# Last step of a ternary weight quantisation moved from VectorE to accumulating DMAs on GpSimd's queue

## The chip, the cores and the metric

The kernel runs on one core of one Trainium2 chip. The metric is the device time of one execution in microseconds (us), of which the median over several runs is compared. All times below are in us unless marked ns.

## The reference, cut to what matters

One transformer block with adaptive layer norm. Input `x` is 2 x 512 x 256 in float32. A modulation vector per batch gives shifts, scales and gates. Attention over 512 rows comes first, then a feed-forward part whose weights are quantised to three values:

```python
def ternary_quant(w_fp32, g=64):
    w = w_fp32.astype(jnp.bfloat16)
    w_g = w.reshape(-1, g)
    scale = jnp.clip(jnp.mean(jnp.abs(w_g), axis=-1, keepdims=True), 1e-08, None)
    q = jnp.clip(jnp.round(w_g / scale), -1, 1)
    w_hat = (q * scale).reshape(w.shape)
    return w + jax.lax.stop_gradient(w_hat - w)

gu = einsum('bsd,hd->bsh', x, ternary_quant(w_gate_up))     # w_gate_up 2048 x 256
gate, up = split(gu, 2)
h = silu(gate) * up
out = einsum('bsh,dh->bsd', rms_norm(h), ternary_quant(w_proj))   # w_proj 256 x 1024
```

What is returned is not `w_hat` but `w + (w_hat - w)`, with a rounding to bfloat16 after the difference and another after the sum. The sum is the step that the change moves.

## The kernel before, in words

**Weights.** The two weight matrices are cut into six chunks of 128 x 1024. Chunk k is the k-th in the order `QORDER`: chunks 0 to 3 are of `w_gate_up`, 4 and 5 of `w_proj`. For each chunk ScalarE casts the loaded values to bfloat16 (`cast`, L569), group sums of magnitudes are made, and VectorE then runs `quantise(k, step)` (L935) with steps 0 to 6: group scale, its inverse, the ratio rounded to int16 (L958), the clip to -1 and 1 (L961), ratio times scale into the tile `diff` (L966), minus the weight (L968), plus the weight (L970). Each step waits for the step before it by a semaphore; the last one, step 6, raises `s_diff`. `diff` has three slots (`NDIFF`), and `wq` keeps the bfloat16 weights.

**From `diff` to TensorE.** SyncE's queue waits for `s_diff` and issues a transposing DMA from `diff` to `wTb` (`transpose_w`, L349), which has two slots. ScalarE copies each transposed chunk in two halves, `w_t(k, 0)` and `w_t(k, 1)`, into `wguT` (L595) or `wprT` (L599) and raises `s_wT`. TensorE waits for `s_wT` at three places: ahead of `hidden("gate", 0)` for chunks 0 and 1, ahead of `hidden("gate", 4)` for chunks 2 and 3, and ahead of `output(0)` for chunks 4 and 5.

**Feed-forward.** There are 16 steps u, each a `gate` and an `up` product of four matmuls on 512 columns (L1385). ScalarE makes `silu(u)` from the gate's bank (L606), VectorE multiplies the up bank by it (`product`, L976), ScalarE squares that product (`square`, L618) and copies it rounded (`product_hi`, L624), VectorE keeps the remainder (`product_lo`, L982), and GpSimd adds the squares up (`accumulate(u)`, L452; `sq` has three slots). `squares(b)` on TensorE (L1394) sums them over partitions, and eight `output(n)` of 32 matmuls each (L1405) follow; VectorE scales and adds them, SyncE stores them.

**Order.** Nothing is scheduled at run time. Each of the five engines has a list of calls written out by hand, and runs them strictly in that order: whatever waits for a semaphore holds back all that stands behind it on its engine. The eight PSUM banks are shared by a fixed table (`_ORDER`): `take` makes TensorE wait for the reader of a bank's previous use. So `squares(0)` uses bank 1, whose previous use is `up(9)`, and waits for `product_lo(9)`. The order of GpSimd around the change is its list in L455 to L496: `add_bias` (L431), `inverse_deviation2` (L435, L436), `input_lo` (L446), `accumulate` (L452), `rms_of` (L442). ScalarE's list around the projection's chunks is `w_t(4, 0)`, `square(9)`, `product_hi(8)`, `w_t(4, 1)`, `silu(11)`, `product_hi(9)`, and later `silu(14)`, `w_t(5, 0)`, `w_t(5, 1)`. Around chunk 3 it is `product_hi(1)`, `w_t(3, 0)`, `w_t(3, 1)`, `square(2)`, `silu(3)`.

Of the kernel before, what the change touches and what calls it, by code (L numbers as in the profile page):

```python
# [55 lines left out]

SUMS = -1
ACT_SUMS = [3, 4]
RATIO_STEPS = 6
NDIFF = 3  # L60
QORDER = [0, 2, 1, 3, 4, 5]

# [30 lines left out]
def build(nc, x_d, wqkv_d, bqkv_d, wout_d, bout_d, wgu_d, wpr_d, c_d, wmod_d, out_d):  # L93
    ctx = ExitStack()
    with ctx:
# [5 lines left out]
        def sem(name):  # L101
            return ctx.enter_context(nc.semaphore(name))
# [157 lines left out]
        s_scaleB = sem("s_scaleB")  # L260
        s_diff = sem("s_diff")
        s_wT = sem("s_wT")
        d_wT = [sem(f"d_wT{k}") for k in range(NCH)]
        s_sg = sem("s_sg")
        s_g = sem("s_g")
# [39 lines left out]
        @block.sync  # L305
        def _(sp):
            x_v = x_d.rearrange("b (p i) d -> b p (i d)", p=P)
            wmod_v = wmod_d.rearrange("(p k) n -> p k n", p=P)
            wqkv_v = wqkv_d.rearrange("(m p j) d -> p m j d", m=3, p=P)
            gu_v = wgu_d.rearrange("(c t p) d -> c p t d", p=P, t=CT)  # L310
            pr_v = wpr_d.rearrange("(o p) h -> o p h", p=P)
            out_v = out_d.rearrange("b (p i) d -> b p (i d)", p=P)

            def load_x(b, half):
                i = TB // 2 * half
                sp.dma_start(x[:, b * TB + i:b * TB + i + 2, :].rearrange("p i d -> p (i d)"),
                             x_v[b, :, i * D:(i + 2) * D]).then_inc(d_x[2 * b + half], 16)

            def load_modulation(part):
                a, z_ = ((0, 2), (2, 3), (3, 6))[part]  # L320
                sp.dma_start(wmod[:, :, a * D:z_ * D], wmod_v[:, :, a * D:z_ * D])                  .then_inc((d_modA, d_modG, d_modB)[part], 16)

            def load_c():
                sp.dma_start(crow[:, :], c_d).then_inc(d_c, 16)

            def load_query_key():
                for m in (1, 0):
                    sp.dma_start(wqkv[:, m, :, 0:D], wqkv_v[:, m, :, :]).then_inc(d_wqk, 16)

            def load_value():  # L330
                sp.dma_start(wqkv[:, 2, :, 0:D], wqkv_v[:, 2, :, :]).then_inc(d_wv, 16)

            def load_out():
                sp.dma_start(wout[:, :, :], wout_d.rearrange("(o p) d -> p o d", p=P)).then_inc(d_wout, 16)

            def load_w(k):
                c = QORDER[k]
                if k >= STAGE:
                    sp.wait_ge(s_cast, k - STAGE + 1)
                if c < GU_CHUNKS:  # L340
                    sp.dma_start(raw[:, k % STAGE, :].rearrange("p (t d) -> p t d", t=CT), gu_v[c]).then_inc(d_w[k], 16)
                else:
                    sp.dma_start(raw[:, k % STAGE, :], pr_v[c - GU_CHUNKS]).then_inc(d_w[k], 16)

            def transpose_w(k):
                sp.wait_ge(s_diff, k + 1)
                if k >= 2:
                    sp.wait_ge(s_wT, 2 * (k - 2) + 2)
                sp.dma_start_transpose(wTb[:, k % 2, :, :], diff[:, k % NDIFF, :]).then_inc(d_wT[k], 16)  # L349

            def broadcast(src, ready, dram, stored, dst, landed):
                sp.wait_ge(ready, 1)
                sp.dma_start(dram.rearrange("r p -> p r"),
                             src[:, :, :].rearrange("p b o -> p (b o)"), allow_slow_non_contiguous=True).then_inc(stored, 16)
                sp.wait_ge(stored, 16)
                sp.dma_start(dst[:, :, :].rearrange("p b d -> p (b d)"),
                             dram.rearrange("r p -> (r p)").partition_broadcast(P)).then_inc(landed, 16)

            def spread_bias():
                broadcast(gcb, s_gcb, gcb_d, d_gcbs, gcbB, d_gcb)  # L360

            def spread_gate():
                broadcast(gbc, s_gbc, gb_d, d_gbs, gbB, d_gb)

            def store(n, count):
                sp.wait_ge(s_out, n + count)
                b, i = n // TB, n % TB
                sp.dma_start(out_v[b, :, i * D:(i + count) * D],
                             x[:, n:n + count, :].rearrange("p i d -> p (i d)")).then_inc(d_out, 16)

            load_c()
            load_x(0, 0)
            load_x(0, 1)
            load_out()
            load_modulation(1)
            load_query_key()
            load_value()
            load_x(1, 0)
            load_w(0)
            load_x(1, 1)  # L380
            load_w(1)
            load_w(2)
            load_w(3)
            load_w(4)
            load_w(5)
            load_modulation(2)
            spread_bias()
            transpose_w(0)
            transpose_w(1)
            transpose_w(2)  # L390
            transpose_w(3)
            spread_gate()
            transpose_w(4)
            transpose_w(5)
            store(0, 2)
            store(2, 2)
            store(4, 2)
            store(6, 2)
            sp.wait_ge(d_out, 16 * 4)
# [3 lines left out]
        def _(pool):  # L403
# [24 lines left out]
            def add_bias(n):  # L428
                pool.wait_ge(d_gcb, 16)
                pool.wait_ge(s_z, n + 1)  # L430
                pool.tensor_tensor(x[:, n, :], x[:, n, :], gcbB[:, n // TB, :], ALU.add).then_inc(s_xb, 1)  # L431

            def inverse_deviation2(n):
# [2 lines left out]
                pool.tensor_tensor(rstd2[:, n:n + 1], ve2[:, n:n + 1], nhalf[:, n:n + 1],  # L436
                                   ALU.pow).then_inc(s_rstd2, 1)

            def rms_of(b):
                t = slice(b * TB, b * TB + TB)  # L440
                pool.wait_ge(s_msq, b + 1)
                pool.tensor_tensor(rms[:, t], msq[:, t], nhalf[:, t], ALU.pow).then_inc(s_rms, 1)  # L442
# [17 lines left out]
            rstd_of(3)  # L460
            input_lo(1, 0)
            input_lo(1, 1)
            add_bias(0)
            add_bias(1)
            add_bias(2)
            add_bias(3)
            add_bias(4)
            inverse_deviation2(0)
            inverse_deviation2(1)
            add_bias(5)  # L470
            inverse_deviation2(2)
            inverse_deviation2(3)
            input_lo(2, 0)
            input_lo(2, 1)
            inverse_deviation2(4)
            add_bias(6)
            inverse_deviation2(5)
            add_bias(7)
            accumulate(1)
# [2 lines left out]
            inverse_deviation2(7)  # L482
            accumulate(3)
            accumulate(4)
            accumulate(5)
            accumulate(6)
            accumulate(7)
            accumulate(9)
            accumulate(10)
            accumulate(11)  # L490
            accumulate(12)
# [253 lines left out]
        def _(dve):  # L745
# [189 lines left out]
            def quantise(k, step):  # L935
# [16 lines left out]
                if step == 0:  # L952
                    ins = dve.tensor_scalar(gscale[:, c, :], gsum[:, c, :], 1.0 / GROUP, MIN_SCALE,
                                            ALU.mult, ALU.max)
                elif step == 1:
                    ins = dve.reciprocal(ginv[:, c, :], gscale[:, c, :])
                elif step == 2:
                    ins = dve.scalar_tensor_tensor(groups(q), groups(wq[:, c, :]), 1.0 / SPLIT,  # L958
                                                   each_of(ginv, c), ALU.mult, ALU.mult)
                elif step == 3:  # L960
                    ins = dve.tensor_scalar(q, q, 1.0, -1.0, ALU.min, ALU.max)  # L961
                elif step == 4:
                    dve.wait_ge(s_scaleB, k + 1)
                    if k >= NDIFF:
                        dve.wait_ge(d_wT[k - NDIFF], 16)
                    ins = dve.tensor_tensor(diff[:, k % NDIFF, :], q, scaleB[:, k % 2, :], ALU.mult)  # L966
                elif step == 5:
                    ins = dve.tensor_tensor(diff[:, k % NDIFF, :], diff[:, k % NDIFF, :], wq[:, c, :], ALU.subtract)  # L968
                else:
                    ins = dve.tensor_tensor(diff[:, k % NDIFF, :], diff[:, k % NDIFF, :], wq[:, c, :], ALU.add)  # L970
                ins.then_inc(s_ratio[k % 2] if step < RATIO_STEPS else s_diff, 1)

            def product(u):
# [78 lines left out]
            inverse_sum(0)  # L1052
            inverse_sum(1)
            values(4)
            quantise(0, 6)
            quantise(1, 4)
            t_lo(1, 0)
            quantise(2, 0)
# [12 lines left out]
            quantise(2, 4)  # L1071
            values(6)
            residual(1)
            quantise(1, 6)
            mean2_of(0)
            stats2_of(1)
            inverse_sum(3)
# [20 lines left out]
            quantise(3, 2)  # L1098
            inverse_sum(5)
            row_maximum(7)  # L1100
            quantise(2, 6)
            inverse_sum(6)
            residual(4)
            quantise(3, 3)
# [11 lines left out]
            quantise(4, 3)  # L1116
            product(0)
            mean2_of(5)
            quantise(3, 6)
            quantise(5, 0)  # L1120
            residual(6)
            quantise(4, 4)
# [26 lines left out]
            quantise(5, 3)  # L1149
            product(6)  # L1150
            product_lo(4)
            quantise(4, 6)
            product(7)
            product_lo(5)
            product(8)
# [5 lines left out]
            product_lo(8)  # L1161
            product(10)
            product_lo(9)
            quantise(5, 6)
            product(11)
            product(12)
            mean_squares(0)
# [379 lines left out]
```

## Time and profile before

| what | value |
|---|---|
| median of 3 runs | 113.81 us (113.69 to 114.15) |
| the profiled execution's own time | 113.97 us |
| its span in the trace | 112.2 us |
| busy: TensorE, weight loads, VectorE, ScalarE, GpSimd | 106.5, 92.3, 92.3, 75.6, 49.2 us |
| granted clock of TensorE | 1.00 over the whole span |

The span is the stretch between the first and the last instruction that the profiler saw; the 1.8 us between it and the execution's own time lie around it. PE is TensorE's matmuls, PEld its weight loads, DVE VectorE, ACT ScalarE, POOL GpSimd, SP SyncE; a q behind a name (SPq) is the engine's queue that issues DMAs. Instructions that issue a DMA are not counted as busy.

### The profile page before, as it was taken

Reading aid. Unit: us, or ns where it says so; the run is one execution under the profiler, and the core shown is the slowest. Engines: PE = TensorE matmul, PEld = TensorE weight load, DVE = VectorE, ACT = ScalarE, POOL = GpSimd, SP = SyncE. Lnnn points to the kernel's source line nnn. Section 1 sums busy time; section 2 is a strip of 40 time slices with the busy share of each in tenths; the row PEclk is TensorE's granted clock in tenths of the full one; section 3 lists DMA queues with packets and bytes.
Section 4 is the critical chain, followed back from the end, with each engine's and each line's share of the span. In section 5 each row is a group of like instructions: output and inputs, shape, how many; then the busy total and the mean of one; then the engine's idle time right before and its main releaser. Section 6 shows DMA issues by size and latency. Waiting matters only on the chain.

```text
span 112.2 us, 2059 instructions
## 1 busy us (share of the span) xinstructions
PE 106.5 (95%) x636; PEld 92.3 (82%) x636; DVE 92.3 (82%) x243; ACT 75.6 (67%) x184; POOL 49.2 (44%) x64
## 2 busy tenths in 40 slices
PE   5969999999999999999999999999999999999970
PEld 5958996998887798888888888788888889999970
DVE  0078899999989999989999999999989766558551
ACT  1402769989989696868898899669999698300000
POOL 4033069007249100562099677535964819643000
PEclk9999999999999999999999999999999999999999
DMA  3899999700132200500090050002400500002222
GB/s 43 312 363 368 358 357 367 271 3 0 31 71 55 38 0 0 94 0 0 3 99 0 7 88 3 0 0 100 92 4 0 94 0 0 6 0 94 94 94 94
DMA packets 13158, 10.10 MB, mean 90 GB/s; under 512 B 7766, under 2 KB 11100, under 8 KB 13148
## 3 DMA queue, kind: packets, MB, share of 16 engines
q1 hardware_dynamic: 12868, 9.45, 30.1%
q10 hardware_dynamic: 280, 0.53, 1.9%
q8 instruction: 5, 0.08, 0.3%
q14 instruction: 5, 0.04, 0.3%
HBM read 7.35 MB, written 1.05 MB: 75 GB/s over the span
## 4 chain that ended last, share of the span: by engine, by line
PE 95%; issue 1%; DVE 1%; POOL 0%; POOLq 0%
PE bank L1385 27%; PE bank L1337 15%; PE bank L1405 14%; PE bank L1372 12%; PE bank L1295 5%; PE bank L1211 5%; PE bank L1236 3%; PE bank L1363 3%; PE bank L1248 2%; PE bank L1313 2%; PE bank L1265 2%; PE bank L1394 1%; PE bank L1324 1%; PE bank L1303 1%; PE bank L1275 1%
## 5 line engine op out<-in xcount | busy, mean ns | idle before, releaser
L1385 PE MATMUL bank<-hhi,wguT 128*128 128x512 f32 x64 | 26.0, 406 | 0.0
L1385 PE MATMUL bank<-hlo,wguT 128*128 128x512 f32 x64 | 25.2, 395 | 0.0
L452 POOL TENSOR_TENSOR acc<-acc,sq 128x512 f32<-128x512 f32 x14 | 19.6, 1403 | 12.0 <-ACT sq L618 11.6
L1405 PE MATMUL bank<-wprT,ghi 128*128 128x256 f32 x64 | 15.5, 284 | 0.0
L1405 PE MATMUL bank<-wprT,glo 128*128 128x256 f32 x64 | 15.4, 283 | 0.0
L446 POOL TENSOR_TENSOR hlo<-h,hhi 128x512 fp32r<-128x512 f32 x6 | 7.8, 1304 | 16.7 <-ACT hhi L531 11.5
L1372 PE MATMUL bank<-V,PT 128*128 128x256 f32 x64 | 14.8, 379 | 0.0
L1385 PEld LDWEIGHTS bank<-hhi,wguT 128*128 128x128 f32 x64 | 12.0, 188 | 2.9 <-issue 0.2
L1385 PEld LDWEIGHTS bank<-hlo,wguT 128*128 128x128 f32 x64 | 12.0, 188 | 2.6
L982 DVE TENSOR_TENSOR glo<-bank,ghi 128x512 fp32r<-128x512 f32 x16 | 10.8, 683 | 3.2 <-ACT ghi L624 3.2
L1372 PEld LDWEIGHTS bank<-V,PT 128*128 128x128 f32 x64 | 11.8, 190 | 1.5
L1405 PEld LDWEIGHTS bank<-wprT,glo 128*128 128x128 f32 x64 | 12.3, 192 | 0.0
L1405 PEld LDWEIGHTS bank<-wprT,ghi 128*128 128x128 f32 x64 | 12.3, 192 | 0.0
L976 DVE TENSOR_TENSOR bank<-bank,sg 128x512 f32<-128x512 f32 x16 | 10.8, 689 | 1.2 <-PE bank L1385 1.2
L606 ACT ACTIVATE sg<-bank 128x512 f32<-128x512 f32 x16 | 9.8, 612 | 2.7 <-PE bank L1385 1.4
L624 ACT ACTIVATE ghi<-bank 128x512 fp32r<-128x512 f32 x16 | 9.9, 616 | 0.0
L618 ACT ACTIVATE sq<-bank 128x512 f32<-128x512 f32 x14 | 8.5, 609 | 1.9 <-DVE bank L976 1.9
L431 POOL TENSOR_TENSOR x<-x,gcbB_sb 128x256 f32<-128x256 f32 x8 | 6.9, 878 | 3.8 <-DMA gcbB_sb<-gcb_scratch 3.8
L579 ACT ACTIVATE absw<-wq 128x64 bf16<-128x64 bf16 x32 | 7.7, 246 | 0.0
L435 POOL TENSOR_SCALAR ve<-mv 128x1 f32<-128x1 f32 x8 | 2.6, 329 | 11.2 <-DVE mv L922 11.1
L997 DVE SCALAR_TENSOR_TENSOR y<-bank,rms,gbB_sb 128x256 f32<-128x256 f32 x8 | 3.9, 482 | 4.3 <-PE bank L1405 2.6
L526 ACT ACTIVATE h<-bank,modc 128x512 f32<-128x512 f32 x8 | 6.1, 776 | 1.9 <-PE bank L1236 1.9
(131 smaller groups left out, 249.3 us busy)
## 6 DMA issues: line engine op xcount, KB each, us to landing
raw<-in_L_ffn_w_gate_up SPq DMA_DIRECT2D x4, 512.0 KB, 8.3
x<-in_L_attn_hidden_states SPq DMA_DIRECT2D x4, 256.0 KB, 5.5
raw<-in_L_ffn_w_proj SPq DMA_DIRECT2D x2, 512.0 KB, 5.3
out<-x SPq DMA_DIRECT2D x4, 256.0 KB, 2.0
wqkv<-in_L_attn_w_qkv SPq DMA_DIRECT2D x3, 256.0 KB, 5.8
wmod<-in_L_wmod SPq DMA_DIRECT2D x1, 768.0 KB, 12.7
wmod<-in_L_wmod ACTq DMA_DIRECT2D x1, 512.0 KB, 5.2
wout<-in_L_attn_w_out SPq DMA_DIRECT2D x1, 256.0 KB, 5.2
```

Of the source, the lines that this page charges most:

```text
L446: pool.tensor_tensor(hlo[:, dc, use % B, :], h32[:, dc, :], hhi[:, dc, use % B, :].bitcast(F32), ALU.subtract).then_inc(s_lo[use], 1)
L452: pool.tensor_tensor(acc[:, b, :], acc[:, b, :], sq[:, u % NSQ, :], ALU.add).then_inc(s_acc, 1)
L579: ins = act.activation(absw[:, cols_g], wq[:, c, cols_g], ACT.Abs, accum_out=gsum[:, c, g:g + 1])
L606: act.activation(sg[:, u % 2, :], ps[:, :], ACT.Silu).then_inc(s_sg, 1)
L618: act.activation(dst, ps[:, :], ACT.Square).then_inc(s_sq, 1)
L624: act.activation(ghi[b][:, c * CT + t, :], ps[:, :], ACT.Copy).then_inc(s_ghi, 1)
L976: dve.tensor_tensor(ps[:, :], ps[:, :], sg[:, u % 2, :], ALU.mult).then_inc(s_g, 1)
L982: dve.tensor_tensor(glo[b][:, c * CT + t, :], ps[:, :], ghi[b][:, c * CT + t, :].bitcast(F32), ALU.subtract).then_inc(s_glo, 1)
L1337: ins = pe.matmul(out, a[h], b[g], start=(k == h == g == 0), stop=(h == 1 and k == steps - 1))
L1372: ins = pe.matmul(ps[:, 0:D], PT[:, n % 2, k * P:(k + 1) * P], V[:, b * TB + k, :], start=(k == 0), stop=(k == TB - 1))
L1385: ins = pe.matmul(ps[:, :], wguT[:, c + (0 if name == "gate" else PR_CHUNKS), dc, t, :], half[:, dc, b, :], start=(dc == 0 and h == 0), st ...
L1405: ins = pe.matmul(ps[:, 0:D], half[b][:, ht, i * P:(i + 1) * P], wprT[:, ht, :], start=(ht == 0 and h == 0), stop=(ht == HT - 1 and h == 1))
```

## The change

The sum leaves VectorE. `quantise` ends with step 5 (minus the weight), which now raises `s_diff`. A new function `add_w(k)` on GpSimd waits for it and issues a DMA that adds `wq` onto `diff` in place; its completion raises one of six new semaphores, and `transpose_w(k)` waits for that one. Six calls of `add_w` are put into GpSimd's list, and six calls of `quantise(k, 6)` leave VectorE's list; all else keeps its order.

```diff
-RATIO_STEPS = 6
+RATIO_STEPS = 5
...
+        d_add = [sem(f"d_add{k}") for k in range(NCH)]
...
             def transpose_w(k):
-                sp.wait_ge(s_diff, k + 1)
+                sp.wait_ge(d_add[k], 16)
                 if k >= 2:
                     sp.wait_ge(s_wT, 2 * (k - 2) + 2)
...
+            def add_w(k):
+                pool.wait_ge(s_diff, k + 1)
+                pool.dma_start(diff[:, k % NDIFF, :], wq[:, QORDER[k], :], accum_op=ALU.add).then_inc(d_add[k], 16)
+
...
             input_lo(1, 1)
+            add_w(0)
             add_bias(0)
...
             add_bias(4)
+            add_w(1)
             inverse_deviation2(0)
...
             inverse_deviation2(3)
+            add_w(2)
             input_lo(2, 0)
...
             add_bias(6)
+            add_w(3)
             inverse_deviation2(5)
...
             accumulate(4)
+            add_w(4)
             accumulate(5)
...
             accumulate(9)
+            add_w(5)
             accumulate(10)
...
-                elif step == 5:
+                else:
                     ins = dve.tensor_tensor(diff[:, k % NDIFF, :], diff[:, k % NDIFF, :], wq[:, c, :], ALU.subtract)
-                else:
-                    ins = dve.tensor_tensor(diff[:, k % NDIFF, :], diff[:, k % NDIFF, :], wq[:, c, :], ALU.add)
...
-            quantise(0, 6)
...
-            quantise(1, 6)
...
-            quantise(2, 6)
...
-            quantise(3, 6)
...
-            quantise(4, 6)
...
-            quantise(5, 6)
```

## Rows read from the trace of the kernel before

**Rows 1.** The page's chain of work that ended last, its share by engine

```profile
PE 95%; issue 1%; DVE 1%; POOL 0%; POOLq 0%
```

**Rows 2.** Waits of PE: waited for, us in total, times, longest

```profile
PE bank L1211 <- POOL nhalf L406: 1.2, 1, 1.2
PE bank L1248 <- issue: 1.0, 1, 1.0
```

**Rows 3.** Tile diff: ns min/median/max, first and last start, DMA to landing

```profile
L968 DVE TENSOR_TENSOR diff<-diff,wq x6: 678/683/693, 31.8 to 83.5; 128x1024 bf16<-128x1024 bf16 x6
L970 DVE TENSOR_TENSOR diff<-diff,wq x6: 650/683/885, 33.5 to 86.2; 128x1024 bf16<-128x1024 bf16 x6
...
DMA to landing us min/median/max: 3.1/3.1/4.5
```

**Rows 4.** Timeline of SP's queue: start, us, the transposes of chunks 3, 4, 5

```profile
63.18 1.23 SPq L349 DMA_TRANSPOSE wTb<-diff  x1
...
78.89 1.24 SPq L349 DMA_TRANSPOSE wTb<-diff  x1
...
86.94 1.23 SPq L349 DMA_TRANSPOSE wTb<-diff  x1
```

**Rows 5.** Timeline of ACT: start, us; transposed chunks copied, and two steps between them

```profile
44.19 1.15 ACT L595 ACTIVATE wguT<-wTb 128x512 fp32r<-128x512 bf16 x2
...
60.19 0.62 ACT L595 ACTIVATE wguT<-wTb 128x512 fp32r<-128x512 bf16 x1
...
66.36 1.15 ACT L595 ACTIVATE wguT<-wTb 128x512 fp32r<-128x512 bf16 x2
...
82.45 0.67 ACT L599 ACTIVATE wprT<-wTb 128x512 fp32r<-128x512 bf16 x1
82.96 0.64 ACT L618 ACTIVATE sq<-bank 128x512 f32<-128x512 f32 x1
...
84.92 0.67 ACT L624 ACTIVATE ghi<-bank 128x512 fp32r<-128x512 f32 x1
...
90.24 1.14 ACT L599 ACTIVATE wprT<-wTb 128x512 fp32r<-128x512 bf16 x2
```

**Rows 6.** Timeline of PEld: first weight loads of gate(4), squares(0), output(0)

```profile
67.95 0.19 PEld L1385 LDWEIGHTS bank<-hhi,wguT 128*128 128x128 f32 x1
...
86.56 1.09 PEld L1394 LDWEIGHTS bank<-ones,acc 128*128 128x128 f32 x8
...
92.12 0.19 PEld L1405 LDWEIGHTS bank<-wprT,ghi 128*128 128x128 f32 x1
```

**Rows 7.** Timeline of DVE: steps 5 and 6 of chunk 3, product_lo(9)

```profile
60.32 0.69 DVE L968 TENSOR_TENSOR diff<-diff,wq 128x1024 bf16<-128x1024 bf16 x1
...
62.50 0.65 DVE L970 TENSOR_TENSOR diff<-diff,wq 128x1024 bf16<-128x1024 bf16 x1
...
85.62 0.69 DVE L982 TENSOR_TENSOR glo<-bank,ghi 128x512 fp32r<-128x512 f32 x1 [0.19 <-ACT ghi L624]
```

**Rows 8.** Timeline of POOL: start, us, what stands ahead of or behind each add_w

```profile
32.41 4.40 POOL L431 TENSOR_TENSOR x<-x,gcbB_sb 128x256 f32<-128x256 f32 x5 [3.80 <-DMA gcbB_sb<-gcb_scratch]
...
50.47 0.57 POOL L436 TENSOR_TENSOR rstd<-ve,nhalf 128x1 f32<-128x1 f32 x1
...
60.80 0.81 POOL L431 TENSOR_TENSOR x<-x,gcbB_sb 128x256 f32<-128x256 f32 x1
...
65.54 2.19 POOL L452 TENSOR_TENSOR acc<-acc,sq 128x512 f32<-128x512 f32 x1 [0.72 <-ACT sq L618]
...
77.02 5.76 POOL L452 TENSOR_TENSOR acc<-acc,sq 128x512 f32<-128x512 f32 x4 [3.22 <-ACT sq L618]
...
86.75 1.30 POOL L452 TENSOR_TENSOR acc<-acc,sq 128x512 f32<-128x512 f32 x1 [1.43 <-ACT sq L618]
```

**Rows 9.** DMA issues: out<-in, engine, count, KB each, us from issue to landing

```profile
out<-x SPq DMA_DIRECT2D x4, 256.0 KB, 2.0
...
gcb_scratch<-gcb SPq DMA_DIRECT2D x1, 2.0 KB, 8.4
```

## The prediction

> **What bounds the kernel now.** I read the chain of work that ended last first: 95% of it is TensorE, 1% VectorE [rows 1]. The waits of TensorE come next: it waits for GpSimd's first constants and once for an issue, 2.2 us in all at the start, and for nothing afterwards [rows 2]. The granted clock is 1.00 throughout, so there is no clock to win back. TensorE is therefore the bound, and VectorE, busy in 82% of the span, is not waited for. Work taken from VectorE can end nothing earlier. What the change can do is make a transposed chunk late, and the tightest views are the timelines around the three places where TensorE waits for one.
>
> **What is removed.** Six additions on VectorE, at 683 ns the median [rows 3]; successive instructions start about 0.6 us apart, so VectorE gains some 3.6 us. None of it is on the path: 0 us. They are hidden by TensorE's full row, and if that cover were gone they would be worth at most these 3.6 us.
>
> **What is added.** Six DMAs on GpSimd, six semaphores, and a longer path for each chunk: step 5 ends, GpSimd reaches add_w in its list, the DMA lands, then SyncE's transpose (3.1 us to landing), then two copies on ScalarE. Let L be the time from the issue of an accumulating DMA to its landing. No row shows one. The same tile, read by the transposing DMA, lands after 3.1 us and once after 4.5 [rows 3], with an issue of 1.23 us [rows 4]; a plain store of a 256 KB tile lands after 2.0 [rows 9]. I bound L by 1.6 from below (a store that writes to HBM takes 2.0, and here the target is the SBUF) and 4.5 from above, and take 3.1: it is the nearest row, same tile, same bytes, SBUF to SBUF, and the read of the target that an accumulate adds to a copy speaks for more than the store's 2.0.
>
> The Trainium skill, "DMA: Bandwidth & Descriptors", section "Anatomy of one DMA — SWDGE (gpsimd) path", gives 2.0 us plus bytes over 436 GB/s for a DMA from GpSimd; an estimate by that page is 2.6 us for 256 KB, and the sum below would then be 2.2 us in place of 3.8. No row here shows such a DMA, and the sum goes by the rows.
>
> Now chunk by chunk. I give a semaphore 0.05 us on ScalarE and 0.1 ahead of a weight load, both by choice.
>
> Chunks 0, 1, 2: hidden. GpSimd is free for add_w(1) after five add_bias, at 36.81; with add_w(0) ahead of them holding it for as long as the transpose's issue holds SP, at 38.0 [rows 4, 8]. Then 38.0 + 3.1 + 3.1 = 44.2, and ScalarE does not start on chunk 0 before 44.19 nor on chunk 1 before 45.3 [rows 5]. Chunk 0's step 5 ends 31.8 + 0.7 = 32.5 [rows 3] and lands through both DMAs by 38.7. For chunk 2, GpSimd is free at 51.04 [rows 8]; 51.04 + 3.1 + 4.5 (the slow transpose) = 58.6, ahead of the 60.19 at which it is copied [rows 5]. Cost 0; their cover lasts to L of about 4.5 for chunks 1 and 2. The hold of GpSimd for the issue (0.3 to 1.3 us) delays add_bias and inverse_deviation2, which VectorE reads some 3 us later or more: 0 too.
>
> Chunk 3: step 5 ends at 61.01 [rows 7], but GpSimd ends add_bias(6) at 60.80 + 0.81 = 61.61 [rows 8], so the DMA starts then and the transpose at 61.61 + L, against 63.18 before [rows 4], where VectorE's step 6 had ended at 63.15 [rows 7]. Before: 63.18 + 3.1 = 66.28, copies 66.36 to 67.51 [rows 5], gate(4)'s first load 67.95 [rows 6], 0.34 spare after the 0.1. After: 61.61 + L + 3.1 + 0.05 + 1.15 + 0.1 = 66.01 + L against 67.95, that is L - 1.94. With L = 3.1: **+1.2 us**. ScalarE's silu(3) moves by 1.5 with it, and up(4), which needs its bank, comes 0.9 us after gate(4): just in time.
>
> From here all times of before are meant as moved by that stall, for GpSimd's, ScalarE's and TensorE's rows alike.
>
> Chunk 4: add_w(4) stands behind accumulate(4), which ends at 77.02 + 1.44 = 78.46, rounded 78.4 [rows 8], while the transpose used to start at 78.89 [rows 4]. It lands at 78.4 + L + 3.1 = 81.5 + L, which is 84.6, and ScalarE, which came to w_t(4, 0) at 82.45 [rows 5], stands for 2.2 us with square(9), product_hi(8), silu(11) and product_hi(9) behind it. TensorE doesn't use chunk 4 yet, but squares(0) takes the bank of up(9), whose reader product_lo(9) waits for product_hi(9). That one ends 84.92 + 0.67 - 82.45 = 3.14 after w_t(4, 0) starts; with 0.05, product_lo's 0.69 [rows 7], 0.05 and 0.1: 85.5 + L against the load at 86.56 [rows 6], L - 1.04. With L = 3.1: **+2.1 us**.
>
> Chunk 5: add_w(5) stands behind accumulate(9), which waits for square(9), itself behind the late w_t(4, 0). Start of w_t(4, 0) 81.55 + L, square(9) ends 0.51 + 0.64 later [rows 5], accumulate 0.05 + 1.30 [rows 8]: issue at 84.05 + L = 87.15, later than before's step 6. Transpose at 90.25, landed 93.35, copies 1.14 [rows 5]: 94.6 with the semaphores. The load of output(0), 92.12 [rows 6], has moved by the 2.1 to 94.2. **+0.5 us** (L - 2.6). The squares behind, accumulate and rms move as TensorE does.
>
> **Sum**, for the L of 3.1: 1.2 + 2.1 + 0.5 = 3.8 us on 113.97, and about 3 L - 5.6 in general while all three are late. 3.7 to 3.8 on the median of 113.81 (0.16 below the profiled one) gives **117.6 us**. At L = 2.0 the sum is 0.1 + 1.0 + 0 = 1.1 (114.9); at 4.5 it is 7.9 (121.7).
>
> **The rivals.**
>
> (a) Not slower. The DMA lands so fast that the detour fits: chunk 4 is the place that decides, as it is late first. Its price is L - 1.04, so it vanishes at L = 1.0 and is within 0.5% up to 1.6. For it: in chunks 3 and 4 GpSimd issues 1.6 and 0.5 us ahead of the moment at which VectorE's addition let the transpose go [rows 4, 7, 8]. Against it: not one 256 KB DMA in the trace lands in under 2.0 [rows 9]. Then 113.8 us. The order of the lists leaves no way to a real gain, as TensorE has no wait to give back [rows 2].
>
> (b) VectorE and GpSimd get into each other's way while the DMA is being issued. The rows show GpSimd's accumulate at 2.19 us where 1.30 is usual [rows 8], beside a busy VectorE. If each issue is drawn out by such 0.9 us, L is 4.0 and the sum 6.4: 120.2 us. Against it: most accumulates are near their usual length (5.76 for four). The Trainium skill, "SBUF — State Buffer", section "Who interferes with whom", says that a DMA from GpSimd's queue can be stalled by a VectorE instruction in a 2-port mode, as its descriptors are written through a port the two share; by that rule the trace agrees in that GpSimd work stretches beside VectorE's (2.19 for 1.30), and no run yet shows it for a DMA.
>
> (c) The accumulate moves its bytes in small pieces or at a much lower rate than a copy. The 2 KB write of single elements takes 8.4 us to land [rows 9], so shape can cost far more than bytes. With L = 6 the sum is 12.4, and chunks 1 and 2 begin to be late too: 126 us or more. Against it: the rows of `diff` and `wq` are 2 KB in one piece.
>
> (d) L lies between the store and the transpose, 1.6 to 2.6: mostly chunk 4 is late. 0.6 to 2.2 us, 114.4 to 116.0.
>
> **How the numbers follow.** My forecast (L 2.6 to 4.0, 116.0 to 120.2) has 0.53, (b) 0.13, (c) 0.10, (d) 0.16, (a) 0.08. About 0.5%, or 0.57 us, can be told from no change. Of (a), 0.02 is faster and 0.06 within 0.5%; slower is all the rest, 0.92. The range leaves out (a), the fastest part of (d), and (c): from L of 1.8 (114.6) to L of 4.5 (121.8).
>
> **What would show it.** In the profile after: six DMAs from POOL's queue, the transpose starting L after the ends named above; TensorE waiting ahead of gate(4) (1.2), squares(0) (2.1) and output(0) (0.5) for ScalarE or VectorE; ScalarE idle ahead of w_t(3, 0), w_t(4, 0) and w_t(5, 0), ended by the transposing DMA; VectorE 4.4 us less busy in 6 fewer instructions. The prediction is wrong if L is off 3.1 by more than one, if a wait shows at chunks 0 to 2, or if ScalarE's wait at w_t(4, 0) doesn't come through to squares(0).

## The result, and the profile after

The changed kernel takes 119.56 us, the median of four executions (118.9 to 120.33), against 113.78 before (four executions, where 113.81 was the median of three): 5.8 us more, a ratio of 1.0497 with a 95% interval of 1.0469 to 1.0525. It is slower, as forecast, and lies inside the range (114.6 to 121.8), 2.0 us above the forecast of 117.6. The profiled execution is the slowest of the four: 120.33 us, with a span of 118.5. Here and below a ratio leaves out executions over 1.5% above the fastest of their kernel, while a median keeps them.

The page of the kernel after, its head and its chain of work that ended last by engine. In the three slice lines each digit is a fortieth of the span, here 3 us:

```profile
span 118.5 us, 2059 instructions
...
PE   6979999999999999999999979999966999999980
...
PEclk9999999999999999999999999999996569999997
...
PE 72%; DMA 11%; POOL 6%; ACT 4%; issue 3%; DVE 1%; ACTq 0%; POOLq 0%
```

TensorE was 95% of the chain [rows 1] and is 72%; DMAs, which had no part in it, are 11%. And TensorE's granted clock, 1.00 throughout before, falls in slices 31 to 33. VectorE has the 6 instructions fewer (243 to 237), but its busy time fell by 2.1 us (92.3 to 90.2), not by the 4.4 that the prediction named as a sign; TensorE's time does not hang on it.

Of the waits of all engines, the four that answer to the steps of the prediction (us in total, times, longest):

```profile
PEld bank L1397 <- DVE glo L991: 2.5, 1, 2.5
...
ACT wprT L610 <- DMA wTb<-diff: 2.6, 1, 2.6
...
ACT wguT L606 <- DMA wTb<-diff: 1.6, 1, 1.6
...
PEld bank L1388 <- ACT wguT L606: 1.3, 1, 1.3
```

TensorE, which waited for nothing after its start [rows 2], waits 1.3 us ahead of gate(4) for the copies of chunk 3, and 2.5 us ahead of squares(0) for product_lo(9). Behind both stands ScalarE, held by the transposing DMA for 1.6 and 2.6 us.

GpSimd's timeline, the DMAs of chunks 3, 4 and 5, and the DMA issues with the time from issue to landing:

```profile
61.25 0.92 POOL L442 DMA_DIRECT2D diff<-wq  x1
...
79.53 0.95 POOL L442 DMA_DIRECT2D diff<-wq  x1 [0.30 <-POOL acc L457]
...
88.88 0.88 POOL L442 DMA_DIRECT2D diff<-wq  x1 [0.30 <-POOL acc L457]
```

```profile
diff<-wq POOLq DMA_DIRECT2D x6, 256.0 KB, 3.4
```

The issue holds GpSimd for 0.9 us and the data have landed 3.4 us after its start (3.3 to 3.5 over the six). ScalarE's timeline at the copies of chunks 3, 4 and 5, as in rows 5:

```profile
67.75 1.15 ACT L606 ACTIVATE wguT<-wTb 128x512 fp32r<-128x512 bf16 x2 [1.62 <-DMA wTb<-diff]
...
86.05 0.63 ACT L610 ACTIVATE wprT<-wTb 128x512 fp32r<-128x512 bf16 x1 [2.56 <-DMA wTb<-diff]
...
95.95 1.14 ACT L610 ACTIVATE wprT<-wTb 128x512 fp32r<-128x512 bf16 x2
```

And TensorE's weight loads at the three places, as in rows 6:

```profile
68.96 0.19 PEld L1388 LDWEIGHTS bank<-hhi,wguT 128*128 128x128 f32 x1 [1.35 <-ACT wguT L606]
...
89.92 1.78 PEld L1397 LDWEIGHTS bank<-ones,acc 128*128 128x128 f32 x8 [2.49 <-DVE glo L991]
...
98.50 0.19 PEld L1408 LDWEIGHTS bank<-wprT,ghi 128*128 128x128 f32 x1
```

Set against 67.95, 86.56 and 92.12 [rows 6], they are 1.0, 3.4 and 6.4 us late. This execution began 0.3 us faster, in the initial loads, so gate(4) cost 1.3; squares(0) added 2.35; and from there to output(0) another 3.0 came on top, while no engine waited for a DMA there: chunk 5 was copied by 97.1, ahead of the load at 98.50. What filled that stretch shows in the busy time by window (PE, PEld, DVE, ACT, POOL, then the granted clock, DMA share, GB/s):

```profile
68.90:86.20 17.30, 17.24 (x78) 13.85 (x79) 14.79 (x26) 13.14 (x26) 10.30 (x11) 1.00 0.24 47
86.20:89.90 3.70, 1.68 (x8) 1.00 (x6) 2.02 (x4) 3.70 (x8) 2.16 (x2) 1.00 0.00 0
89.90:91.80 1.90, 1.87 (x9) 1.88 (x9) 1.17 (x2) 1.90 (x5) 1.47 (x2) 0.51 0.80 138
91.80:98.90 7.10, 7.10 (x22) 5.64 (x23) 3.29 (x6) 3.79 (x9) 2.25 (x2) 0.65 0.20 37
```

TensorE's weight loads stood still for 2.5 us and its matmuls for 2.0 (the row of 86.20 to 89.90); the matmuls came back at a granted clock of 0.51, the 1.2 GHz level, and stayed low for part of the next 7 us. The same work from squares(0) to output(0) took 5.56 us before and 8.58 here. That is the 3.0, and 1.3 + 2.35 + 3.0 - 0.3 gives the 6.4 us between the two profiled executions (120.33 and 113.97).

### The profile page after: what moved, and what is told of

Read it like the earlier page. It is cut to its first block, busy times and chain, and to the rows that moved or that the text cites. A ratio compares the mean times of both kernels' runs of the same rounds, so it can differ in the third digit from the quotient of the medians.

```text
span 118.5 us, 2059 instructions
## 1 busy us (share of the span) xinstructions
PE 110.2 (93%) x636; PEld 94.6 (80%) x636; DVE 90.2 (76%) x237; ACT 75.6 (64%) x184; POOL 53.6 (45%) x70
## 4 chain that ended last, share of the span: by engine, by line
PE 72%; DMA 11%; POOL 6%; ACT 4%; issue 3%; DVE 1%; ACTq 0%; POOLq 0%
PE bank L1340 14%; PE bank L1408 13%; PE bank L1388 12%; PE bank L1375 7%; DMA diff<-wq 6%; DMA wTb<-diff 5%; PE bank L1298 5%; PE bank L1214 4%; PE bank L1239 3%; PE bank L1366 3%; PE bank L1397 2%; POOL hlo L451 2%; PE bank L1251 2%; PE bank L1316 2%; PE bank L1268 1%
## 5 line engine op out<-in xcount | busy, mean ns | idle before, releaser
L1388 PE MATMUL bank<-hhi,wguT 128*128 128x512 f32 x64 | 27.5, 430 | 0.9 <-ACT wguT L606 0.9
L1388 PE MATMUL bank<-hlo,wguT 128*128 128x512 f32 x64 | 26.5, 415 | 0.0
L457 POOL TENSOR_TENSOR acc<-acc,sq 128x512 f32<-128x512 f32 x14 | 19.1, 1362 | 16.5 <-ACT sq L629 16.1
L1388 PEld LDWEIGHTS bank<-hhi,wguT 128*128 128x128 f32 x64 | 13.0, 203 | 4.6 <-ACT wguT L606 1.3
L1388 PEld LDWEIGHTS bank<-hlo,wguT 128*128 128x128 f32 x64 | 12.9, 201 | 2.9
L442 POOL DMA_DIRECT2D diff<-wq x6 | 5.6, 940 | 4.8 <-DVE diff L979 4.2
L969 DVE SCALAR_TENSOR_TENSOR quant<-wq,ginv 128x1024 int16<-128x1024 bf16 x6 | 7.3, 1218 | 0.0
```

Of the source, the lines that this page charges most:

```text
L457: pool.tensor_tensor(acc[:, b, :], acc[:, b, :], sq[:, u % NSQ, :], ALU.add).then_inc(s_acc, 1)
L1388: ins = pe.matmul(ps[:, :], wguT[:, c + (0 if name == "gate" else PR_CHUNKS), dc, t, :], half[:, dc, b, :], start=(dc == 0 and h == 0), st ...
```

## The experiments

Unless said otherwise, each is the kernel before with the functions of the change (`add_w` and the new wait in `transpose_w`), and a list that names the chunks that go by DMA; the others keep VectorE's step 6. The code is cut to the lines that differ. Medians are set against the kernel before on the same chip (113.92 to 113.96). Runs c012 to c5 ask which chunk pays.

```diff
+BY_DMA = [0, 1, 2]      # c012;  [3]: c3;  [4]: c4;  [5]: c5
...
             def transpose_w(k):
-                sp.wait_ge(s_diff, k + 1)
+                if k in BY_DMA:
+                    sp.wait_ge(d_add[k], 16)
+                else:
+                    sp.wait_ge(s_diff, k + 1)
```

**Chunks 0, 1 and 2 alone.** 

> Chunks 0, 1 and 2 are summed by DMAs on GpSimd's queue, chunks 3, 4 and 5 by VectorE as before. Late chunks (theory): the detour of 3.4 us is covered in these chunks, no wait of TensorE, within 0.3 us of before. Contention and hold (rival): each DMA costs about a sixth of the 5.8 us, so about 2.9 us slower.

Measured 113.83 us, ratio 0.9984 (0.9957 to 1.0011). Three of the six DMAs, with their holds of GpSimd and their bytes, cost nothing: their cover held, and a cost that every DMA brings is out.

**Chunk 3 alone.** 

> Only chunk 3 by DMA. Late chunks: gate(4) waits, 66.01 + 3.35 - 67.95 = 1.4 us slower, about 115.2, and the clock stays at 1.00, since the wait is short. Contention and hold: about 1 us. Here the two lie close; the wait's place tells them apart: one wait ahead of gate(4) under the theory, none of that size under the rival.

Measured 115.18 us, 1.3 more, ratio 1.0105 (1.0078 to 1.0132). The wait is where it should be; TensorE's weight loads of this kernel:

```profile
69.25 0.19 PEld L1405 LDWEIGHTS bank<-hhi,wguT 128*128 128x128 f32 x1 [1.40 <-ACT wguT L613]
```

The mean clock of its executions is 0.994 to 1.00, as in those of before.

**Chunk 4 alone.** 

> Only chunk 4 by DMA. Late chunks: ScalarE waits some 2.5 us at w_t(4, 0) and TensorE 2.4 us at squares(0), then chunk 5 comes from VectorE in time or up to 0.5 us late: 2.4 to 2.9 us slower at full clock. If the lowered clock follows the wait at squares(0), up to 3 us more in the executions where it falls, and none in others. Contention and hold: about 1 us.

Measured 117.85 us, 3.9 more, ratio 1.0369 (1.0314 to 1.0424). The weight loads of this kernel, then two windows of it (columns as above):

```profile
89.02 0.97 PEld L1414 LDWEIGHTS bank<-ones,acc 128*128 128x128 f32 x8 [2.60 <-DVE glo L1002]
```

```profile
86.30:90.00 3.70, 1.54 (x12) 1.10 (x10) 3.02 (x5) 3.45 (x7) 1.87 (x2) 1.00 0.00 0
90.00:93.50 3.50, 3.50 (x10) 2.76 (x10) 2.12 (x5) 1.57 (x3) 1.97 (x2) 0.51 0.40 75
```

squares(0) is 89.02 - 86.56 = 2.5 us late, and output(0) 3.9 (96.00 against 92.12): 2.5 is the wait, 1.4 the half clock after it. All four executions had a lowered mean clock (0.968 to 0.985). One DMA of six thus costs alone two thirds of what all six cost, by way of ScalarE, VectorE and one PSUM bank, at a point where TensorE needs nothing of that chunk.

**Chunk 5 alone.** 

> Only chunk 5 by DMA. Late chunks: accumulate(9) is no longer late and the DMA starts at about 85.4, lands at 88.7, the transpose at 91.8, copies end 93.0: output(0) is 1.0 us late, 1.0 us slower. Contention and hold: about 1 us as well; the place of the wait tells them apart (output(0)).

Measured 115.10 us, 1.2 more, ratio 1.0106 (1.0072 to 1.0139). GpSimd's timeline and the weight loads, in an execution of 115.65 us:

```profile
86.05 1.07 POOL L449 DMA_DIRECT2D diff<-wq  x1 [0.31 <-POOL acc L464]
```

```profile
93.85 0.19 PEld L1425 LDWEIGHTS bank<-wprT,ghi 128*128 128x128 f32 x1 [1.39 <-ACT wprT L617]
```

The wait falls at output(0), as expected; the DMA started at 86.05 in this execution, later than the 85.4 expected. The clock held (0.994 to 1.00). The four groups of chunks sum to 6.3 us, where all six cost 5.3 to 5.8: the parts are not quite additive.

**DMAs that nobody waits for.** VectorE keeps all six sums.

```diff
+            def add_w(k):
+                pool.wait_ge(s_ratio[k % 2], RATIO_STEPS * (k // 2 + 1))
+                if k == 0:
+                    pool.wait_ge(s_spare, 1)
+                if k % 2:
+                    ins = pool.dma_start(spare[:, 3 + k // 2, :], wq[:, QORDER[k], :])
+                else:
+                    ins = pool.dma_start(spare[:, k // 2, :], wq[:, QORDER[k], :], accum_op=ALU.add)
+                ins.then_inc(d_add[k], 16)
...
             rstd_of(3)
+            pool.memset(spare[:, 0:3, :], 0.0).then_inc(s_spare, 1)
```

> VectorE makes all six sums as before, and GpSimd besides issues six DMAs of the same 256 KB from wq to a spare tile at the places of the change, of which nothing waits: chunks 0, 2, 4 accumulating, 1, 3, 5 plain copies. Late chunks (theory): within 0.3 us of before, since only the wait for the landing costs. Contention and hold (rival): some 3 us or more slower. The landings also price the accumulate against a plain copy of the same queue: if the third stream of bytes costs, the plain ones land 0.5 to 0.7 us sooner than 3.4 us.

Measured 115.92 us, ratio 1.0174 (1.0156 to 1.0192): 2.0 us more, where the theory said nothing. The trace shows two causes, and both come from how this experiment was built. GpSimd's timeline has the memset that I added, and VectorE's the work beside it, which took 0.64 us before:

```profile
19.22 2.65 POOL L476 MEMSET spare<- 128x3072 bf16 x1
```

```profile
20.48 1.87 DVE L815 TENSOR_SCALAR z<-x,mv,rstd 128x256 f32<-128x256 f32 x2
```

A clip of VectorE at 26.29 took another 1.41 us in place of 0.43 beside GpSimd's `input_lo`, ScalarE's softmax waited 1.76 us for VectorE, and TensorE runs about 1.1 us late from 29.95 on. The rest comes at chunk 4: the accumulating DMA started at 79.69 and the transpose at 79.97, both in flight together; the transpose landed after 4.6 us in place of 3.1, the DMA after 3.9. ScalarE's timeline:

```profile
84.62 0.63 ACT L621 ACTIVATE wprT<-wTb 128x512 fp32r<-128x512 bf16 x1 [0.93 <-DMA wTb<-diff]
```

and squares(0) waits 0.9 us. At chunk 0 the two overlapped too, and landed after 4.4 (DMA) and 4.5. In the change the transpose waits for the DMA, and its own landed after 3.0 to 3.2. But the kernel before has a transpose, chunk 2's, that landed after 4.5 us with no other DMA of the program in flight [rows 3], so an overlap is not the only thing that makes one late, and that it did so here is likely, but not shown. This run does not show that a DMA awaited by nobody is free in any place; c012 shows it for three places only. It does give the prices: away from a transpose, the accumulating DMA held GpSimd 0.96 us and landed after 3.3, the plain copies held it 0.60 to 0.63 and landed after 2.3 to 2.4.

**Plain copies, awaited.** The change with the word `accum_op=ALU.add` gone. The sum is left out: `diff` becomes the weight itself.

> The change with plain copies in place of accumulating DMAs, at the same places and awaited in the same way; the sum is left out, diff becomes the weight itself. A plain copy landed after 2.4 us against 3.35. Late chunks: by 3 L - 5.6 with L of 2.4 chunk 3 costs 0.45, chunk 4 1.35 and chunk 5 nothing, 1.8 us over before, and the clock stays up. Contention and hold (rival): GpSimd is held 0.62 us in place of 0.95, so two thirds of the cost stay, some 3 us or more.

Measured 116.12 us, ratio 1.0169 (1.0102 to 1.0235). The executions whose mean clock was 0.995 and 1.00 took 115.33 and 115.43 us, 1.4 to 1.5 more than before; one at 0.985 took 116.81. Its weight loads, in an execution of 116.81 us:

```profile
68.05 0.19 PEld L1388 LDWEIGHTS bank<-hhi,wguT 128*128 128x128 f32 x1 [0.33 <-ACT wguT L606]
...
87.99 0.97 PEld L1397 LDWEIGHTS bank<-ones,acc 128*128 128x128 f32 x8 [1.47 <-DVE glo L991]
```

Waits of 0.33 and 1.47, where 0.45 and 1.35 were expected, and none at output(0). In the change the two were 1.35 and 2.49, so a microsecond less of landing took about a microsecond off each: the law of the sum holds. That the clock would stay up was wrong for that execution; a window of it (columns as above):

```profile
90.00:92.00 2.00, 2.00 (x7) 1.51 (x6) 1.29 (x2) 0.21 (x1) 0.95 (x1) 0.50 0.71 131
```

So the clock fell here after a wait of 1.5 us, while it held after the 1.4 us of chunk 3 alone and of chunk 5 alone, at other places.

**All six, issued as early as the data allow.** Three calls stand elsewhere than in the change; here are their new places.

```diff
             inverse_deviation2(4)
+            add_w(3)
             add_bias(6)
...
             inverse_deviation2(7)
+            add_w(4)
             accumulate(3)
...
             accumulate(7)
+            add_w(5)
             accumulate(9)
```

> All six sums by DMA, but issued as soon as step 5 allows: add_w(3) ahead of add_bias(6), add_w(4) ahead of accumulate(3), add_w(5) ahead of accumulate(9). Late chunks: chunks 4 and 5 are covered, chunk 3 issues at about 60.7 instead of 61.3 and stays 0.8 us late at gate(4), no fall of the clock: 0.8 to 1.0 us slower than before. Contention and hold: nothing changes against the change as it is, 5.8 us slower.

Measured 114.97 us, ratio 1.0088 (1.0067 to 1.0110), 1.0 more. Some five sixths of the change's cost go with three lines of GpSimd's list, though no DMA became shorter: the six landed after 3.3 us or more, chunk 4's after 4.4 and its transpose after 4.5. Chunk 3's started at 61.1, hardly earlier than in the change (61.25), and its wait stayed. The only waits of note in its weight loads at the three places:

```profile
68.89 0.19 PEld L1405 LDWEIGHTS bank<-hhi,wguT 128*128 128x128 f32 x1 [1.22 <-ACT wguT L613]
...
93.15 0.19 PEld L1425 LDWEIGHTS bank<-wprT,ghi 128*128 128x128 f32 x1 [0.22 <-ACT wprT L617]
```

**The same, and VectorE makes chunk 3's last steps earlier.**

```diff
+            add_w(3)
             inverse_deviation2(4)
...
             quantise(3, 3)
+            quantise(3, 4)
+            quantise(3, 5)
-            quantise(5, SUMS)
             quantise(4, 0)
...
             inverse_sum(7)
-            quantise(3, 4)
+            quantise(5, SUMS)
             quantise(4, 2)
-            quantise(3, 5)
```

> As the run before, and VectorE makes chunk 3's steps 4 and 5 ahead of its work on chunks 4 and 5, with add_w(3) right behind input_lo(2, 1). Late chunks: the DMA starts at about 58.4, no chunk is late, the same time as before within 0.3 us; not faster, as TensorE has no wait to give back. Contention and hold: still some 3 us or more slower. If VectorE's relief were worth something, this one would be faster than before.

Measured 114.99 us, ratio 1.0090 (1.0068 to 1.0112): not the tie that was expected, and no better than the run above. Its profile is of an execution of 118.39 us, the others took 114.91 to 115.08, so it can't tell where the 1.0 us of those lies; that stays open. It does show one thing that made it long. Timelines of VectorE and GpSimd:

```profile
33.33 4.46 DVE L986 TENSOR_TENSOR diff<-quant,scaleB 128x1024 bf16<-128x1024 int16 x1
```

```profile
33.47 3.76 POOL L437 TENSOR_TENSOR x<-x,gcbB_sb 128x256 f32<-128x256 f32 x5
```

A product that took 0.68 us in the run above (all six early, at 33.29) took 4.46 us here and ended only after GpSimd's five additions, which ran faster than usual (3.76 for 4.40, [rows 8]). The run above had an execution of 118.47 us too; it has no trace, so whether it was the same stays open. The Trainium skill, "SBUF — State Buffer", section "Who interferes with whom", says that a VectorE instruction with two inputs in SBUF contends with a GpSimd instruction that reads SBUF, and that the order of issue decides which of them blocks. By that rule the trace agrees that the two contend, at 4.46 for 0.68; on the order it does not bear the rule out, as the blocked VectorE instruction shows the earlier start (33.33 against 33.47), as far as starts so close can be read.

**Five early, chunk 3 by VectorE.**

```diff
+BY_DMA = [0, 1, 2, 4, 5]
```

> Chunks 0, 1, 2, 4 and 5 by DMA, those of 4 and 5 issued as early as in the run with all six early; chunk 3 by VectorE as before. Late chunks: no wait is left, within 0.3 us of before, and not faster. If contention costs as well, up to 1 us slower.

Measured 113.90 us over ten executions, ratio 0.9998 (0.9986 to 1.0010). No wait above 0.2 us is left at the three places, and there is no gain: five of six additions have left VectorE for nothing. That answers what the relief is worth.

**A wait without a DMA.** Before, with n additions on a spare tile.

```diff
+            def pad(n):
+                for i in range(n):
+                    dve.tensor_tensor(spare[:, i, :], wq[:, 0, :], wq[:, 1, :], ALU.add)
...
             product(10)
+            pad(4)      # idle4;  pad(2): idle2
             product_lo(9)
```

> Before, with no DMA added, but four additions of 0.6 us on a spare tile put into VectorE's list ahead of product_lo(9), so that TensorE waits some 2.2 us at squares(0). If the wait is what lowers the clock, it falls to 1.2 GHz after it in some executions and the time is 2.2 us plus 1 to 3 us over before. If the DMAs lower it, the clock stays at 2.4 GHz and the time is 2.2 us over.

Measured 118.57 us, ratio 1.0329 (1.0242 to 1.0416). The wait was 3.0 us, longer than the 2.2 expected. The executions took 116.87 us at a mean clock of 1.00, 118.50 at 0.985, 118.64 at 0.979 and 119.94 at 0.967. Windows of the last one:

```profile
86.40:89.80 3.40, 0.80 (x6) 0.36 (x4) 3.40 (x5) 0.66 (x2) 1.59 (x1) 1.00 0.00 0
89.80:97.00 7.20, 7.20 (x22) 5.90 (x22) 3.41 (x7) 3.89 (x8) 1.32 (x2) 0.53 0.20 36
```

No DMA was added, and the clock falls to the same level at the same place, in some executions and not in others (116.87 against 118.50 is 1.6 us). So a wait ahead of squares(0) is enough to lower it, without any DMA of GpSimd; why one execution kept its clock stays open.

> Before with two additions of 0.6 us ahead of product_lo(9): TensorE waits 1.0 us at squares(0). The wait lowers the clock (theory, as with four additions), but here it is as short as those at gate(4) and output(0), after which the clock held: 1.0 us over before and a granted clock of 1.00. If the place matters and not the length, the clock falls here as well and 1 to 3 us come on top.

Measured 115.67 us, ratio 1.0152 (1.0125 to 1.0180): 1.7 more, not 1.0. TensorE waited 0.8 us at squares(0) and then twice more, as VectorE's list was by then late; the clock held (0.994 to 1.00).

```profile
87.20 0.97 PEld L1400 LDWEIGHTS bank<-ones,acc 128*128 128x128 f32 x8 [0.77 <-DVE glo L987]
...
90.33 0.19 PEld L1391 LDWEIGHTS bank<-hhi,wguT 128*128 128x128 f32 x1 [0.55 <-ACT sg L607]
...
91.72 0.19 PEld L1391 LDWEIGHTS bank<-hhi,wguT 128*128 128x128 f32 x1 [0.64 <-DVE glo L987]
```

**The change once more.** 

> The change once more, for executions whose clock stays up. Late chunks: 4.5 us over before while the clock holds (1.4 at gate(4), 2.35 at squares(0), 0.8 at output(0)), and 5.5 to 6.5 us where it falls after squares(0), the wait at output(0) then being covered.

Measured 119.24 us, ratio 1.0462 (1.0445 to 1.0480), 5.3 more, with a mean clock of 0.980 to 0.986: none held its clock. With a fallen clock 5.5 to 6.5 was expected, so this is a miss by 0.2. The weight loads at the three places, in an execution of 119.27 us:

```profile
69.49 0.19 PEld L1388 LDWEIGHTS bank<-hhi,wguT 128*128 128x128 f32 x1 [1.54 <-ACT wguT L606]
...
90.45 0.97 PEld L1397 LDWEIGHTS bank<-ones,acc 128*128 128x128 f32 x8 [2.49 <-DVE glo L991]
...
97.43 0.19 PEld L1408 LDWEIGHTS bank<-wprT,ghi 128*128 128x128 f32 x1
```

Against [rows 6] they are 1.5, 3.9 and 5.3 us late: 1.5 at gate(4), 2.35 at squares(0), and 1.4 for the low clock after it, where the other traced execution paid 3.0. In the first measurement one execution held its clock, at 119.0 us, 5.2 over before and 0.7 more than the 4.5 expected; another, at a mean clock of 0.985, took 118.9. Neither has a trace, so whether the wait at output(0) was paid in the first stays open.

## Why the prediction was right or wrong

**The bound, and the gain of nothing: right.** With five sums off VectorE and no wait left, the time is that of before (0.9998, interval 0.9986 to 1.0010).

**Chunks 0 to 2 hidden: right** (0.9984).

**The landing time: mis-sized.** L was taken as 3.1 from the transpose of the same tile, and measured 3.35 (3.3 to 3.4 for chunks 3, 4 and 5, in both traced executions of the change). The reason given, that the read of the target speaks for more than a copy, was right in kind: 3.35 against 2.4 for a plain copy of the same queue. By 3 L - 5.6 this is 0.75 us of the error of 2.0.

The Trainium skill, "DMA: Bandwidth & Descriptors", section "Anatomy of one DMA — SWDGE (gpsimd) path", gives the estimate of 2.6 us that the prediction worked out; the trace agrees for the plain copy (2.4) and not for the accumulate (3.35), where the measurement decides.

**Chunk 3, L - 1.94: right.** 1.4 at the measured L; 1.3 and 1.5 in the two traced executions of the change, 1.3 alone.

**Chunk 4, L - 1.04 through product_lo(9)'s bank: right.** 2.3 at the measured L; 2.35 in both traced executions of the change, 2.5 alone.

**Chunk 5, +0.5 at output(0): the step that failed.** TensorE did not wait there in either traced execution of the change, and ScalarE waited 0.17 us or less for chunk 5's transpose. The lowered clock had stretched the work ahead of output(0) by 1.4 and 3.0 us, more than the 0.8 that L - 2.6 gives at the measured L. Alone, chunk 5 costs 1.2, with 1.0 expected.

**The clock: missing from the sum.** "There is no clock to win back" was true and only half the question: there was one to lose. After the 2.1 us of idle time that the prediction itself put ahead of squares(0) (2.5 in the traces) TensorE ran at 1.2 GHz for a while, which cost 3.0 us in one traced execution, where it is the largest term, and 1.4 in the other and in the run with chunk 4 alone. As it took the place of the wait at output(0), what it adds to the time is less, by estimate 3.0 or 1.4 less 0.8. In the first measurement it was less still: nothing at a mean clock of 0.985 (118.9 us, against 119.0 at 1.00), and 1.1 to 1.3 us at 0.967 and 0.966 (120.12 and 120.33). So the clock goes with the spread of 1.4 us over the four executions (0.5 before), but it does not explain all that the forecast lacked: the execution at a clock of 1.00 was still 0.7 us above what 3 L - 5.6 gives at the measured L, and that part stays open.

**The result inside the range.** That is in part luck. The range was drawn for L alone, up to 4.5; L was 3.35, and the rest of the way to 119.56 was made by a term that the range did not have.

**The rivals.** (a), a landing short enough to hide: no, as L was 3.35; with plain copies at 2.4 it is still 1.4 us slower or more. (b), a drawn-out issue with L at 4.0: chunks 3 to 5 landed after 3.3 to 3.4, so no; VectorE and GpSimd do get into each other's way, but what a trace shows is VectorE's product stretched, in one execution. (c), small pieces with L at 6: no. (d), L of 1.6 to 2.6: no.

## What to carry to other kernels

A step moved to a DMA is priced by its latency at the tightest consumer, not by the instruction it saves: here 0.6 us of an engine that was not the bound became 3.4 us of issue to landing on a chain with 0.3 us to spare. Follow a late chunk through the engine whose list it stands in: what it holds up there (here a PSUM bank, three steps away) can cost more than its own consumer. And where a forecast puts a wait of a couple of microseconds ahead of TensorE's matmuls, put a lowered clock behind it as a term of its own, with a wider range (here nothing to 3.0 us). Where the step must stay, issue it as soon as its data are ready: here that alone took back some five sixths of the cost.

## What the runs showed of the hardware

- A 256 KB DMA from SBUF to SBUF on GpSimd's queue held GpSimd 0.9 us and landed after 3.3 to 3.5 when accumulating (up to 4.4 in some executions, at chunks 0 and 4), 0.6 and 2.3 to 2.4 as a plain copy (once 3.4, at chunk 0).
- A transposing DMA of a 256 KB tile landed after 3.0 to 3.3 us in the change. Overlapped by an accumulating DMA it landed after 4.5 and 4.6, and that DMA after 4.4 and 3.9; but one of the kernel before took 4.5 with no other DMA of the program in flight.
- After TensorE had waited 2.5 us its matmuls ran at a granted clock of 0.51 (1.2 GHz); the same followed a wait of 3.0 us with no DMA added (0.53) and one of 1.5 us (0.50). After waits of 1.4 us at two other places it stayed at 1.00. One kernel kept its clock in one execution (116.87 us, with four additions added) and lost it in others (118.50 to 119.94).
- A VectorE product of two SBUF tiles stretched from 0.68 to 4.46 us beside an unbroken row of GpSimd additions, and beside GpSimd's memset of 2.65 us a VectorE normalisation stretched from 0.64 to 1.87.
